# A fit stage whose last chunk goes in quarters, and a convolution stage whose first loads and seam copies are re-ordered

## The diff under test

In the fit stage the last chunk is rounded, subtracted, squared and summed in four quarters where the others go in halves; its last stores are shared out differently between the SyncE and ScalarE queues. In the first chunk the second product (channel 1 with both channels) is made and summed for channel 1 alone, and the moment of channels 0 and 1 is copied from the first product. In the last stage the first four units' `fit` tiles are loaded by ScalarE's queue and not by SyncE's, and VectorE makes the input rows and the even seam of unit 0 before the input rows of unit 1.

```diff
+    QUARTERS = tuple(slice(2 * CC * k, 2 * CC * (k + 1)) for k in range(BLK // 2))
...
+        def parts(n):
+
+            return QUARTERS if n == LAST else HALVES
...
@@ GpSimd @@
-                for half, part in enumerate(HALVES):
-                    if (n, half) == (LAST, 1):
+                for k, part in enumerate(parts(n)):
+                    if (n, k) == (LAST, 3):
                         break
-                    pool.wait_ge(fit_rounded, 2 * n + 1 + half)
+                    pool.wait_ge(fit_rounded, 2 * n + 1 + k)
...
@@ SyncE @@
             store(sp, LAST, (0, 1))
+            sp.wait_ge(kept, LAST + 2)
+            store(sp, LAST, (2, 3), (0,))
...
@@ ScalarE @@
             def step(n, r):
-                round_fit(n, r, 0, HALVES[0])
+                round_fit(n, r, 0)
                 if n + 2 < NCH:
                     scale_raw(n + 2)
-                round_fit(n, r, 1, HALVES[1])
-                square(n, 0, HALVES[0])
+                round_fit(n, r, 1)
+                square(n, 0)
                 if n + 2 < NCH:
                     quantise_raw(n + 2)
-                square(n, 1, HALVES[1])
+                square(n, 1)
+                if n == LAST:
+                    round_fit(n, r, 2)
+                    round_fit(n, r, 3)
+                    square(n, 2)
+                    square(n, 3)
 
             chunks(step)
             act.wait_ge(kept, LAST + 2)
-            store(act, LAST, (2, 3))
+            store(act, LAST, (2, 3), (1,))
...
@@ TensorE @@
-                for a in range(2):
-                    pe.wait_ge(prod_ready[a], n + 1)
-                    add_rows(sums[a], prod[a], range(BLK), ident[:, :]).then_inc(summed, 1)
+                pe.wait_ge(prod_ready[0], n + 1)
+                add_rows(sums[0], prod[0], range(BLK), ident[:, :]).then_inc(summed, 1)
+                pe.wait_ge(prod_ready[1], n + 1)
+                if n >= 1:
+                    add_rows(sums[1], prod[1], range(BLK), ident[:, :]).then_inc(summed, 1)
+                else:
+                    for r in range(BLK):
+                        last = pe.matmul(sums[1][:, 1, :], ident[:, :], prod[1][:, CC * r + 1, :],
+                                         start=r == 0, stop=r == BLK - 1)
+                    last.then_inc(summed, 1)
...
-            sum_loss(NCH - 1, 1)
+            for k in range(1, 4):
+                sum_loss(LAST, k)
...
@@ VectorE @@
                 for a in range(2):
+                    own = rows(base[:, :, :])[:, :, a:, :]
                     given = rows(base[:, :, :])[:, :, a:a + 1, :]
-                    v.tensor_tensor(rows(prod[a][:, :, :]), rows(base[:, :, :]),
-                                    given.broadcast_to([128, BLK, CC, WH]), ALU.mult).then_inc(prod_ready[a], 1)
+                    v.tensor_tensor(rows(prod[a][:, :, :])[:, :, a:, :], own,
+                                    given.broadcast_to([128, BLK, CC - a, WH]), ALU.mult).then_inc(prod_ready[a], 1)
...
                 if n == 0:
+                    then(v.tensor_copy(mom[:, 1, 0, :], mom[:, 0, 1, :]))
                     geometry()
...
-                last.then_inc(fit_ready, 1)
+                    if n == LAST or k % 4 == 2:
+                        last.then_inc(fit_ready, 1)
...
-            dve.wait_ge(fit_rounded, 2 * NCH)
-            v.tensor_tensor(miss[:, HALVES[1], :], d[:, LAST % 3, HALVES[1], :].bitcast(F32),
-                            fit[:, LAST % 3, HALVES[1], :], ALU.subtract).then_inc(last_miss_ready, 1)
+            dve.wait_ge(fit_rounded, 2 * LAST + 4)
+            v.tensor_tensor(miss[:, QUARTERS[3], :], d[:, LAST % 3, QUARTERS[3], :].bitcast(F32),
+                            fit[:, LAST % 3, QUARTERS[3], :], ALU.subtract).then_inc(last_miss_ready, 1)
...
@@ last stage, SyncE, ScalarE, VectorE @@
                 for u in range(2):
-                    sp.dma_start(fit[64 * u:64 * u + 64, slot, 0, :], rr[bass.ds(n - UNITS * g, 1), :, :]) \
-                        .then_inc(tile_in[slot], 16)
+                    if at >= XR:
+                        sp.dma_start(fit[64 * u:64 * u + 64, slot, 0, :], rr[bass.ds(n - UNITS * g, 1), :, :]) \
+                            .then_inc(tile_in[slot], 16)
...
+            for n in range(XR):
+                for u in range(2):
+                    act.dma_start(fit[64 * u:64 * u + 64, n, 0, :], rr[n:n + 1, :, :]).then_inc(tile_in[n], 16)
             act.wait_ge(ready, N_READY)
...
             for n in range(2):
                 layer_input(n, n, lambda d: 0)
-            for n in range(2):
                 even_seam(n, n)
```

More of the change, by code:

```diff
@@ L495, in chunks, with store @@
                 step(n, n % 3)
-        def store(eng, n, ks):
+        def store(eng, n, ks, halves=range(2)):
             dst = rr[:, :, :].rearrange("i (p c r) w -> i p c r w", p=2, c=C)
-            for half in range(2):
+            for half in halves:
                 for k in ks:
@@ L521, in step @@
                     product(n + 1, 1)
-                for half, part in enumerate(HALVES):
-                    if (n, half) == (LAST, 1):
+                for k, part in enumerate(parts(n)):
+                    if (n, k) == (LAST, 3):
                         break
-                    pool.wait_ge(fit_rounded, 2 * n + 1 + half)
+                    pool.wait_ge(fit_rounded, 2 * n + 1 + k)
                     if n >= 1:
-                        pool.wait_ge(loss_summed, 2 * n - 1 + half)
+                        pool.wait_ge(loss_summed, 2 * n - 1 + (k // 2 if n == LAST else k))
                     pool.tensor_tensor(miss[:, part, :], d[:, n % 3, part, :].bitcast(F32),
@@ L571, in quantise_raw, with square, round_fit @@
                                      bias=magic_lsb).then_inc(d_ready, 1)
-            def square(n, half, part):
-                if (n, half) == (LAST, 1):
+            def square(n, k):
+                part = parts(n)[k]
+                if (n, k) == (LAST, 3):
                     act.wait_ge(last_miss_ready, 1)
                 else:
-                    act.wait_ge(miss_ready, 2 * n + 1 + half)
+                    act.wait_ge(miss_ready, 2 * n + 1 + k)
                 nc.scalar.activation(miss[:, part, :], miss[:, part, :], ACT.Square).then_inc(squared, 1)
-            def round_fit(n, r, half, part):
-                act.wait_ge(fit_ready, 2 * n + 1 + half)
+            def round_fit(n, r, k):
+                part = parts(n)[k]
+                act.wait_ge(fit_ready, 2 * n + 1 + k)
                 affine(fit[:, r, part, :], inv, magic).then_inc(fit_scaled, 1)
-                act.wait_ge(fit_scaled, 2 * n + 1 + half)
+                act.wait_ge(fit_scaled, 2 * n + 1 + k)
                 affine(fit[:, r, part, :], lsb, magic_lsb).then_inc(fit_rounded, 1)
@@ L611, in add_rows @@
                 return last
-            ROW_HALVES = (range(BLK // 2), range(BLK // 2, BLK))
             def moments(n):
@@ L619, in moments, with sum_loss @@
                 add_rows(sums[2], d[:, n % 3, :, :], range(BLK), ident_r[:, :]).then_inc(summed, 1)
-                for a in range(2):
-                    pe.wait_ge(prod_ready[a], n + 1)
-                    add_rows(sums[a], prod[a], range(BLK), ident[:, :]).then_inc(summed, 1)
-            def sum_loss(n, half):
-                pe.wait_ge(squared, 2 * n + 1 + half)
-                if half == 0 and n >= 1:
+                pe.wait_ge(prod_ready[0], n + 1)
[8 more added lines that the diff above has]
+                    last.then_inc(summed, 1)
+            def sum_loss(n, k):
+                pe.wait_ge(squared, 2 * n + 1 + k)
+                if k == 0 and n >= 1:
                     pe.wait_ge(kept, n)
-                add_rows(sums[3], miss, ROW_HALVES[half], ident[:, :]).then_inc(loss_summed, 1)
+                part = parts(n)[k]
+                add_rows(sums[3], miss, range(part.start // CC, part.stop // CC), ident[:, :]).then_inc(loss_summed, 1)
             def step(n, r):
@@ L733, in coefficients @@
                 for a in range(3):
-                    v.tensor_reduce(mom[:, a, :, :].rearrange("p c b -> p (c b)"),
-                                    sums[a][:, :, :].rearrange("p c (b k) -> p (c b) k", k=BLK), AX.X, ALU.add) \
+                    c = 1 if (n, a) == (0, 1) else 0
+                    v.tensor_reduce(mom[:, a, c:, :].rearrange("p c b -> p (c b)"),
+                                    sums[a][:, c:, :].rearrange("p c (b k) -> p (c b) k", k=BLK), AX.X, ALU.add) \
                         .then_inc(mom_ready, 1)
@@ L763, in select @@
             def select(n, r):
-                dve.wait_ge(loss_summed, 2 * n + 2)
+                dve.wait_ge(loss_summed, 2 * n + len(parts(n)))
                 then(v.tensor_reduce(loss.rearrange("p c b -> p (c b)"),
```

## The program it belongs to

```python
def conv_layer(x, w1, b1, w2, b2):            # layers 0, 1, 3
    out = relu(conv2d_same(x, w1, b1))        # 3x3
    return conv2d_same(out, w2, b2) + x

def fit_layer(x):                             # layer 2
    x_left = pad(x[..., :W - 1], left=1)
    xc = x - x_left
    In_max = abs(xc).max()
    x1 = part_quant1(xc, In_max, 8)           # round to a power-of-two step
    d1 = blocks_8x8(x1)[0]                    # per block: (16 channels, 64 pixels)
    a_base = [d1[ch 0], d1[ch 1], 1]
    flat = (range(d1[ch 0]) < 1e-6) & (range(d1[ch 1]) < 1e-6)
    ATA = a_base @ a_base.T                   # 3x3, the identity where singular
    r = a_base.T @ (inv(ATA) @ a_base @ d1.T) # least-squares fit of every channel
    r1 = part_quant1(r, In_max, 8)
    loss = ((d1 - r1) ** 2).sum(pixels)
    rr = where(flat | (loss > 10), d1, r1)
    return unblock(rr) + x_left
```

## The kernel as it stood

| | before |
|---|---|
| median of 3 runs | 4384.72 us |
| the profiled execution, its time / its span | 4388.98 us / 4387.3 us |
| busy share of the span | PE 96%, DVE 82%, POOL 58%, ACT 53% |
| granted TensorE clock, whole span | 0.983 |
| TensorE busy in 2700 to 2760 us | 27.41 of 60.00 us, clock 0.69 |
| TensorE busy in 2970 to 3000 us | 2.36 of 30.00 us, clock 0.57 |
| TensorE busy in 3000 to 3030 us | 9.33 of 30.00 us, clock 0.61 |
| TensorE busy in 3100 to 3150 us | 50.00 of 50.00 us, clock 1.00 |

### Its profile

The page is one execution under the profiler, slowest core; times in us unless marked ns, Lnnn a source line. Parts: engine busy times, 40 slices in busy tenths (PEclk is TensorE's granted clock), DMA queues, the critical chain, the costliest instruction groups (busy, mean ns, idle before and its releaser), DMA issues. The chain is left out here.

```text
span 4387.3 us, 183640 instructions
## 1 busy us (share of the span) xinstructions
PE 4209.1 (96%) x74466; PEld 1950.2 (44%) x74466; DVE 3602.9 (82%) x4260; ACT 2342.2 (53%) x2130; POOL 2534.4 (58%) x3375
## 2 busy tenths in 40 slices
PE   8999999999999999999999997774999999999998
PEld 3445556666654333334445543331533334443333
DVE  5777777777777777777777776996999999999998
ACT  4555555555555555555555543563666666666665
POOL 3444444444434444444444441882999998999998
PEclk9999999999999999999999998897999999999999
DMA  5555555555555655555555553445777777777776
GB/s 141 169 165 164 168 164 165 167 163 167 166 160 167 167 153 153 150 155 153 151 155 152 151 150 89 93 110 160 252 251 252 253 251 247 253 251 250 254 251 199
DMA packets 440104, 793.36 MB, mean 181 GB/s; under 512 B 103088, under 2 KB 135856, under 8 KB 439984
## 3 DMA queue, kind: packets, MB, share of 16 engines
q1 hardware_dynamic: 323504, 520.64, 38.8%
q0 software_dynamic: 114816, 269.16, 21.8%
q10 hardware_dynamic: 1664, 1.84, 0.1%
HBM read 352.92 MB, written 301.99 MB: 149 GB/s over the span
## 5 line engine op out<-in xcount | busy, mean ns | idle before, releaser
L85 PE MATMUL ps<-h_rows,weights 64*32 64x512 f32 x12288 | 1444.4, 591 | 9.4 <-DVE h_seam L369 8.9
L85 PE MATMUL ps<-h_seam,weights 64*32 64x512 f32 x12288 | 1447.1, 591 | 0.0
L886 POOL DMA_DIRECT2D out<-ow_b x2040 | 1217.1, 603 | 140.8 <-issue 73.7
L369 DVE COPY h_seam<-h_rows 32x1024 f32<-32x1024 f32 x1032 | 707.1, 685 | 605.9 <-ACT h_rows L333 589.8
L238 POOL TENSOR_TENSOR dw<-ow 128x1024 f32<-128x1024 f32 x256 | 483.9, 1890 | 1221.6 <-DVE ow L386 1221.6
L333 ACT ACTIVATE h_rows<-ps,bias_t 128x1024 f32<-128x1024 f32 x508 | 566.3, 1115 | 822.6 <-PE ps L85 799.4
L251 POOL DMA_DIRECT2D x_seam<-x_rows x1030 | 635.8, 623 | 351.5 <-DMA x_rows<-x_in 327.7
L85 PEld LDWEIGHTS ps<-h_rows,weights 64*32 64x32 f32 x12288 | 499.7, 106 | 593.4 <-issue 580.2
L85 PE MATMUL ps_b<-x_seam_b,weights 64*32 64x512 f32 x6192 | 726.6, 590 | 28.0 <-DVE x_seam_b L1027 28.0
L85 PE MATMUL ps<-x_seam,weights 64*32 64x512 f32 x6192 | 730.2, 592 | 21.2 <-DMA x_seam<-x_rows 13.8
L85 PE MATMUL ps<-x_rows,weights 64*32 64x512 f32 x6192 | 731.5, 592 | 0.0
(11 more groups left out here) (112 smaller groups left out, 5686.7 us busy)
## 6 DMA issues: line engine op xcount, KB each, us to landing
x_seam<-x_rows POOLq DMA_DIRECT2D x1030, 128.0 KB, 2.8
layer_rows<-ow SPq DMA_DIRECT2D x256, 512.0 KB, 3.2
left<-layer_rows SPq DMA_DIRECT2D x256, 512.0 KB, 4.1
out<-ow_b POOLq DMA_DIRECT2D x2040, 64.0 KB, 3.1
x_rows<-x_in SPq DMA_DIRECT2D x2036, 64.0 KB, 2.3
fit<-layer_rows SPq DMA_DIRECT2D x512, 128.0 KB, 3.9
layer_differences<-dw SPq DMA_DIRECT2D x128, 128.0 KB, 2.9
raw<-layer_differences SPq DMA_DIRECT2D x64, 256.0 KB, 5.5
```

The costliest lines, as they stand in the source:

```text
L85: last = pe.matmul(ps[32 * c:32 * c + 32, a, :], weights[64 * a:64 * a + 64, k, p, kw, :], src[64 * a:64 * a + 64, e, OFF - 1 + kw:OFF - 1 ...
L369: v.tensor_copy(seam[q:q + 32, slot, :, MIDDLE], rows[q:q + 32, r, :, MIDDLE]).then_inc(done, 1)
L886: eng.dma_start(pair_rows(out, g, u, v, m + p), ow[q:q + 32, slot, v, :]).then_inc(done, 16)
```

## A guess before measuring

TensorE bounds the long convolution stages, but the change acts at the fit stage's two borders; 3.6 + 6.5 + 0.5 + 3.5 = 14.1 us, of which 13 were kept: 4372 us, range 4365 to 4380.

## Timing with the edit

Run time stayed within half a per cent, down by 0.27%.

The kernel after takes 4374.65 us (median of 15 runs, 4372.16 to 4377.86), the kernel before in the same rounds 4386.53 us (4383.01 to 4389.94): a ratio of 0.9973, 95% interval 0.9965 to 0.9981, or 11.9 us less. The profiled execution of after has a span of 4371.9 us.

What follows compares the result with a forecast made beforehand.

Steps and rivals of the forecast that it cites:

- First chunk: Fit stage's first chunk: coefficients wait for TensorE's sums; half of the second product's share goes, about 3.6 us saved.
- a warm-up or a second wait: Reason for keeping 13 us of the 14.1 us sum: some of the gain may vanish there.
- The shorter reduction: First chunk: the shorter reduction was to pay for the added copy.
- Last chunk: End of fit stage: with quarters, eight matmuls fit into idle time and the sum ends about 6.5 us earlier.
- Stores: Last stores of the fit stage, shared out differently between the queues: counted as half a microsecond gained.
- Last stage: Start of last stage: first seam ahead of second input saves 3 us, an earlier first load perhaps 0.5 us.
- ScalarE's eight issues: Last stage: they delay ScalarE's odd seam little, since the first convolution doesn't need it.
- The way to slower: Last stage settles into another alignment: 0.08 us on each of 258 units, 21 us, about 4392 us; slower 0.05.

## Afterwards

### Why the prediction was right, and where a term was off

The forecast was 4372 us, from a sum of about 14 us of which 13 were kept; the measured gain is 11.9 us (4386.53 to 4374.65 us, 15 runs each), inside the range of 4365 to 4380 us and clear of noise (8.3 to 15.4 us by the 95% interval of the ratio). The forecast counted from 4384.72 us, the median of three runs; that is 1.8 of the 2.65 us between 4372 and 4374.65 us. The main cause is what was forecast: three short chains at the borders of the fit stage, where one engine's result is waited for by all, became shorter, and the 1346 us behind them kept their length (1345.88 to 1346.90 us in eight kernels). The largest gain is from the quartering of the last chunk, which by itself, with everything else as before, took the kernel to 0.9986 of its time (0.9977 to 0.9996) and the stretch from the start of the last rounding to the reduction of the last loss to 9.55 us, where the four kernels with the last chunk as before have 14.69 to 16.27 us.

Averaged over the traces that have a part and those that don't, the stretches add up to the measured gain. First chunk, from the first scaling on VectorE to the first fit: 37.44 to 34.02 us, 3.4 us. End of the last chunk, from the last rounding to the last reduction: 15.48 to 9.61 us (without the kernel that moved only ScalarE's first square), 5.9 us. Start of the last stage, from its first issue to its first hidden seam, the copy of the first convolution's rows that the second one waits for: 17.66 to 13.88 us (without the kernels that have only the new order or only the moved loads), 3.8 us. Last stores, from the last reduction to the last stage's first issue: 13.56 to 14.68 us, 1.1 us lost. 3.4 + 5.9 + 3.8 - 1.1 is 12.0 us, against 11.9 us by the medians. With an interval of some 3.5 us to either side of the latter, agreement to 0.1 us is luck; the split rests on the traces, since the times of kernels with one part alone carry about 4 us to either side.

Of the 14.1 us of the sum, 1.1 were held back for a warm-up or a second wait. What the runs show to be missing lies elsewhere: the stores took 1.1 us where half a microsecond of gain was counted, and the last chunk gave 0.6 us less. That the kept 13 came so near 11.9 us is in part luck.

Point by point:

- **First chunk, 3.6 us forecast as a quarter of TensorE's 14.64 us.** Right: TensorE's two sums now take 7.36 and 3.62 us, and with this part alone the stretch to the first fit fell to 34.15 us. The shorter reduction (1.62 for 1.89 us) pays for the copy of 0.18 us, as forecast.
- **Last chunk, 6.5 us forecast.** The mechanism was right and the size a little off, at 5.9 us. TensorE was forecast to begin the third quarter 3.1 us after the last rounding's start and to need 4.95 to 6.9 us for eight matmuls; it began after 3.51 us and needed 5.82 us. By these terms the sum would end between 3001.5 and 3003.4 us, not between 3002 and 3003.4. The 6.9 us don't follow from the rows that the forecast names; the trace of before bears them, for at a granted clock of 0.50 its weight loads there, one for each matmul, start some 0.86 us apart. What was mis-sized is the stretch as it was: its 16.01 us came from one trace, and in the other kernels that leave this part alone it took 14.69, 14.95 and 16.27 us.
- **It is mostly the pieces, not the order.** The forecast gave as the reason for TensorE's late start that the first half's square stands behind the second rounding on ScalarE. Moving that square alone, with halves kept, left 14.22 us of the stretch, 1.3 us under the mean of the four kernels that leave it alone, and a ratio of 0.9996 (0.9986 to 1.0006): the last eight matmuls still waited for half a chunk of rounding, subtracting and squaring. Quarters halve each of these steps, so that the eight begin 3.51 us after the last rounding's start and not 8.54 us. Quarters with the old order were not run, so the 5.9 us belong to pieces and order together.
- **Stores, half a microsecond forecast as a gain.** This step failed, in sign. Two stores moved from ScalarE's queue to SyncE's make six on one queue; SyncE needs 6.92 us to issue them, and the last stage begins 14.68 us after the last reduction. With the share of before put back into the kernel after, it begins after 13.56 us. The forecast gave no reason for its half microsecond; counted from the end of VectorE's choice of rows, issuing ends 0.5 us later with the new share and the last bytes move 1.1 us later, and why these transfers take longer stays open.
- **Last stage, 3 us for the order and 0.5 us for the loads.** The order alone, with all loads on one queue, brought the first seam copy from 10.05 to 7.09 us after the stage's first issue, and the first hidden seam from 17.66 us on average to 14.14 us: 3.0 and 3.5 us. The loads alone brought nothing (ratio 1.0003, 0.9994 to 1.0013): the first input came 0.9 us sooner, the second 0.6 us later, and the seam stood behind both. The Trainium skill, in "DMA: Bandwidth & Descriptors", section "Rules for kernel authors", says that spreading DMAs over several issuing engines saves issue time but gives no bandwidth; the loads-alone trace agrees: the twelve loads of the first four units were issued in 5.38 us and not 7.69, and the highest rate in any fortieth of the stage's first 11.5 us was 413 GB/s against 418 before, though 3.10 and not 2.64 MB moved in that time. Together with the order, the loads bring the first seam copy from 7.09 to 5.96 and 6.33 us in the two kernels with both, but the hidden seam, 13.37 and 14.39 us there, is not resolved from 14.14 us. ScalarE's eight issues did not hold up its odd seam, as forecast: in the kernel after it began at 3018.22 us, right behind the input that it copies, which ended at 3018.13 us.
- **The way to slower, another rhythm of the last stage at 0.08 us a unit, 21 us in all.** It didn't come: from the first hidden seam to the end the eight kernels differ by at most 1.02 us.

### What to carry to other kernels

A kernel that keeps its main engine 96% busy can still be shortened at the borders of its stages, since what is cut from a chain on which every engine waits shifts all that follows; read the border's timeline for the engine that ends last, and make the last piece that feeds it smaller; here a new order ahead of it, with the piece as large as before, gave little. Take the price of such a stretch from several executions: here one trace gave 16.0 us for what three others did in 14.7 to 16.3. And move only what is waited for last: an earlier load gained nothing while the copy it fed stood behind a later one, and the even share of stores was better left as it was.

### What the runs showed of the hardware

The same sixteen matmuls of the last loss, in unchanged code, took 9.90 us in the kernel before and 8.58 us in the kernel in which only the order of copies in the last stage differs, behind these matmuls. The windows view of both (length; busy time of PE, PEld, DVE, ACT and POOL with instructions; then granted TensorE clock, DMA share and GB/s), before first:

```profile
2999.43:3009.33 9.90, 9.90 (x16) 4.04 (x16) 0.48 (x1) 1.91 (x1) 0.00 (x0) 0.72 0.01 2
```

```profile
2996.19:3004.77 8.58, 8.58 (x16) 3.57 (x16) 0.48 (x1) 1.91 (x1) 0.00 (x0) 0.83 0.00 0
```

The mean granted clock was 0.72 and 0.83: both start, after 27.64 and 28.02 us of idle TensorE, at the lower of its two levels, 1.2 GHz, and rise to 2.4 GHz on the way, one earlier than the other. In the two other kernels with this code the sixteen took 8.84 and 10.17 us, at a mean clock of 0.80 and 0.70. In the quartered kernels the last eight matmuls start at the lower level too and took 5.82, 6.00 and 6.36 us, at 0.63, 0.61 and 0.58. Such a stretch has no single price, and the difference of two traces can hold over a microsecond of this alone.
